# U as seven block products instead of eight in a fused attention kernel

## The diff under test

For all images but the first, U is computed as seven products of halves in the scheme that the scores already use: the four sums of G's blocks (S1 to S4) against xn's sums T1 to T4, which were so far read by the scores alone. The blocks of U, called W11, W12, W21 and W22, now come out of running sums in one PSUM bank: ScalarE copies that bank out at a stage of the sum, and VectorE adds another bank to the copy. W12 is read from the bank itself. A21 of G is used for the first image alone. The split sums of G and the split M share one SBUF buffer (ms_hi, ms_lo); both are kept in DRAM, and each is loaded back once an image, 2 MB a time. The moments of the next image come after V's splits instead of between them.

```diff
+        def u_left(part, name, k, kk):
+            at = k * GW + kk * P
+            if name in SUMS:
+                return (ms_hi, ms_lo)[part][:, SUMS[name], at:at + P]
+            return g_block(part, name)[:, at:at + P]
...
+                if at_start(b):
+                    sp.wait_ge(s_gslo, len(SUMS))
+                    sp.dma_start(sums_dram[0], tv_hi[:, 0:KC, :].bitcast(F32)).then_inc(s_sstore, 16)
+                    sp.dma_start(sums_dram[1], tv_lo[:, 0:KC, :].bitcast(F32)).then_inc(s_sstore, 16)
+                else:
+                    sp.wait_ge(s_up[3], KH * b)
+                    sp.dma_start(ms_hi[:].bitcast(F32), m_dram[0]).then_inc(s_mload, 16)
+                    sp.dma_start(ms_lo[:].bitcast(F32), m_dram[1]).then_inc(s_mload, 16)
...
+                if has_next:
+                    sp.wait_ge(s_v, NT * b + NT)
+                    if at_start(b):
+                        sp.wait_ge(s_sstore, 32)
+                    sp.dma_start(ms_hi[:].bitcast(F32), sums_dram[0]).then_inc(s_sload, 16)
+                    sp.dma_start(ms_lo[:].bitcast(F32), sums_dram[1]).then_inc(s_sload, 16)
...
-            def u_turn(b, kk, i):
-
-                if kk == 0 and i == 0:
+            def u_product(b, kk, number, bank, left, rhs, start):
+
+                for k in range(KH):
+                    last = three(ps[:, 4 * kk + bank, :], u_left(0, left, k, kk), u_left(1, left, k, kk),
+                                 right(x_hi, tv_hi, rhs, k), right(x_lo, tv_lo, rhs, k),
+                                 start and k == 0, k == KH - 1, adds=not start)
+                last.then_inc(s_up[number], 1)
...
+            def u1(b, kk):
+                if kk == 0:
                     pe.wait_ge(s_xlo, KC * b + KC)
...
+                results_out(b, 4 * kk + 1)
+                u_product(b, kk, 1, 1, "A11", "B11", True)
+
+            def u2(b, kk):
+                u_product(b, kk, 2, 0, "A12", "B21", True)
+
+            def u6(b, kk):
+                if kk == 0:
+                    pe.wait_ge(s_sload, 32 * b)
+                    pe.wait_ge(s_tlo, 8 * b + KH * RIGHT["T2"] + KH)
+                pe.wait_ge(s_a1, KH * b - KH + kk + 1)
+                u_product(b, kk, 6, 1, "S2", "T2", False)
+
+            def u7(b, kk):
+                results_out(b, 4 * kk + 2)
+                u_product(b, kk, 7, 2, "S3", "T3", True)
+
+            def u5(b, kk):
+                pe.wait_ge(s_a12, KH * b - KH + kk + 1)
+                u_product(b, kk, 5, 1, "S1", "T1", False)
+
+            def u3(b, kk):
+                pe.wait_ge(s_a125, KH * b - KH + kk + 1)
+                u_product(b, kk, 3, 1, "S4", "B22", False)
+
+            def u4(b, kk):
+                if kk == 0:
+                    pe.wait_ge(s_tlo, 8 * b + 8)
+                pe.wait_ge(s_raw, 14 * b + RAW["W22", kk])
+                u_product(b, kk, 4, 2, "A22", "T4", False)
+
+            def score_half(b, p, kk, number, acc, left, rhs, start):
+
+                if p == 0:
+                    pe.wait_ge(s_ulo, 14 * b + SPLIT[left, kk])
+                last = three(acc, left_tile(up_hi, left, kk, p), left_tile(up_lo, left, kk, p),
+                             right(x_hi, tv_hi, rhs, kk), right(x_lo, tv_lo, rhs, kk),
+                             start and kk == 0, kk == KH - 1, adds=not start)
+                if kk == KH - 1:
+                    last.then_inc(s_prod[number], 1)
...
-                    for i in range(4):
-                        u_turn(b, kk, i)
+                u1(b, 0)
+                u2(b, 0)
+                u6(b, 0)
+                u7(b, 0)
+                u5(b, 0)
+                u1(b, 1)
+                u2(b, 1)
+                u3(b, 0)
+                u6(b, 1)
+                u4(b, 0)
+                u7(b, 1)
+                u5(b, 1)
                 p1(b, 0)
-                p7(b, 0)
+                u3(b, 1)
+                u4(b, 1)
+                p7_half(b, 0, 0)
+                p2_half(b, 0, 0)
+                p7_half(b, 0, 1)
                 p6(b, 0)
-                p2(b, 0)
+                p1(b, 1)
+                p2_half(b, 0, 1)
                 p5(b, 0)
...
+            def w_copy(b, kk, product, made, bank, name, half):
+
+                act.wait_ge(s_up[product], KH * b - KH + kk + 1)
+                if name == "W21":
+                    act.wait_ge(s_out_a[kk], 16 * 2 * b)
+                nc.scalar.activation(raw_of(name, kk), ps[:, 4 * kk + bank, :], ACT.Identity,
+                                     bias=u_bias[:, kk + KH * half:kk + KH * half + 1]).then_inc(made, 1)
+
...
+            def u_stage(b):
+                w_copy(b, 0, 1, s_a1, 1, "W11", 0)
+                split_left(b, "A11", 0)
+                w_copy(b, 0, 6, s_a12, 1, "W21", 1)
+                w_copy(b, 0, 5, s_a125, 1, "W22", 1)
+                split_left(b, "A22", 0)
+                w_copy(b, 1, 1, s_a1, 1, "W11", 0)
+                split_left(b, "A11", 1)
+                split_left(b, "S3", 0)
+                w_copy(b, 1, 6, s_a12, 1, "W21", 1)
+                split_left(b, "S1", 0)
+                split_left(b, "S2", 0)
+                split_left(b, "A12", 0)
+                w_copy(b, 1, 5, s_a125, 1, "W22", 1)
+                split_left(b, "S4", 0)
+                split_left(b, "A22", 1)
+                copy_s1(b, 0)
+                split_left(b, "S3", 1)
+                split_left(b, "S2", 1)
+                split_left(b, "S1", 1)
+                split_left(b, "A12", 1)
+                split_left(b, "S4", 1)
...
+            def w_block(b, name, kk, product, copied, bank):
+
+                dve.wait_ge(s_up[product], KH * b - KH + kk + 1)
+                dve.wait_ge(copied, KH * b - KH + kk + 1)
+                nc.vector.tensor_tensor(raw_of(name, kk), ps[:, 4 * kk + bank, :], raw_of(name, kk),
+                                        ALU.add).then_inc(s_raw, 1)
+
...
+            def sum3(b, kk):
+
+                dve.wait_ge(s_up[3], KH * b - KH + kk + 1)
+                dve.wait_ge(s_raw, 14 * b + RAW["W11", kk])
+                if kk == 1:
                     dve.wait_ge(s_out_b, 16 * KC * b)
...
+                nc.vector.scalar_tensor_tensor(out=raw_of("S3", kk), in0=ps[:, 4 * kk + 1, :],
+                                               scalar=u_bias[:, kk:kk + 1], in1=raw_of("W11", kk), op0=ALU.add,
+                                               op1=ALU.subtract, reverse1=True).then_inc(s_raw, 1)
...
+            def u_stage(b):
+                w11(b, 0)
+                split_left(b, "A11", 0)
+                w22(b, 0)
+                split_left(b, "A22", 0)
+                w11(b, 1)
+                split_left(b, "A11", 1)
+                sum3(b, 0)
+                sum1(b, 0)
+                sum2(b, 0)
+                split_left(b, "S3", 0)
+                split_left(b, "S1", 0)
+                split_left(b, "S2", 0)
+                w21(b, 0)
+                sum4(b, 0)
+                split_left(b, "A12", 0)
+                w22(b, 1)
+                split_left(b, "S4", 0)
+                split_left(b, "A22", 1)
+                sum3(b, 1)
+                sum1(b, 1)
+                sum2(b, 1)
+                split_left(b, "S3", 1)
+                split_left(b, "S2", 1)
+                w21(b, 1)
+                split_left(b, "S1", 1)
+                split_left(b, "A12", 1)
+                sum4(b, 1)
+                split_left(b, "S4", 1)
...
+                split_v(b, 4)
+                split_v(b, 5)
+                split_pt(b, 5)
+                split_v(b, 6)
+                split_v(b, 7)
                 if has_next:
-                    moments(b + 1, 0)
-                split_pt(b, 5)
-                split_v(b, 4)
-                if has_next:
-                    moments(b + 1, 1)
-                split_v(b, 5)
+                    for k in range(KC):
+                        moments(b + 1, k)
                 split_pt(b, 6)
-                if has_next:
-                    moments(b + 1, 2)
-                split_v(b, 6)
-                if has_next:
-                    moments(b + 1, 3)
-                split_v(b, 7)
                 split_pt(b, 7)
                 if has_next:
```

More of the change, by code:

```diff
@@ L21 @@
 LEFT = {name: n for n, name in enumerate(("A11", "A12", "A22", "S1", "S2", "S3", "S4"))}
-SPLIT = {name: n + 1 for n, name in enumerate(("A22", "S1", "A11", "S3", "S2", "A12", "S4"))}
-RAW = {name: n + 1 for n, name in enumerate(("S1", "S3", "S2", "S4"))}
+RAW = {made: n + 1 for n, made in enumerate((
+    ("W11", 0), ("W22", 0), ("W11", 1), ("S3", 0), ("S1", 0), ("S2", 0), ("W21", 0), ("S4", 0),
+    ("W22", 1), ("S3", 1), ("S1", 1), ("S2", 1), ("W21", 1), ("S4", 1)))}
+SPLIT = {name: n + 1 for n, name in enumerate((
+    ("A11", 0), ("A22", 0), ("A11", 1), ("S3", 0), ("S1", 0), ("S2", 0), ("A12", 0), ("S4", 0),
+    ("A22", 1), ("S3", 1), ("S2", 1), ("S1", 1), ("A12", 1), ("S4", 1)))}
+PLAIN = {name: n for n, name in enumerate(("A11", "A12", "A22"))}
```

(167 more changed lines are left out.)

90 lines of the change are left out of this document (37 added, 53 removed).

## The program it belongs to

```python
xn = group_norm(x, gn_gamma, gn_beta)          # 32 groups
q = conv1x1(xn, wq, bq).reshape(B, C, H * W)
k = conv1x1(xn, wk, bk).reshape(B, C, H * W)
v = conv1x1(xn, wv, bv).reshape(B, C, H * W)
scale = C ** (-0.5)
energy = jnp.einsum('bci,bcj->bij', q, k) * scale
attn = jax.nn.softmax(energy, axis=-1)
out = jnp.einsum('bij,bcj->bci', attn, v).reshape(B, C, H, W)
out = conv1x1(out, wp, bp)
return out + x
```

## Where the time went without the edit

| what | value |
|---|---|
| time, median of 3 runs | 2060.16 us |
| the profiled execution's own time | 2060.21 us |
| its span, first to last instruction | 2058.4 us |
| TensorE (PE) busy | 2048.4 us, 100% of the span |
| VectorE (DVE) busy | 1552.7 us, 75% |
| ScalarE (ACT) busy | 759.3 us, 37% |
| moved by DMA | 239.46 MB, mean 116 GB/s |
| granted TensorE clock | 1.000 of full speed |

### Profiler output for the unedited kernel

The page is one execution under the profiler, slowest core; times in us unless marked ns, Lnnn a source line. Parts: engine busy times, 40 slices in busy tenths (PEclk is TensorE's granted clock), DMA queues, the critical chain, the costliest instruction groups (busy, mean ns, idle before and its releaser), DMA issues.

```text
span 2058.4 us, 26573 instructions
## 1 busy us (share of the span) xinstructions
PE 2048.4 (100%) x8930; PEld 1675.7 (81%) x8930; DVE 1552.7 (75%) x2736; ACT 759.3 (37%) x1133; POOL 20.3 (1%) x41
## 2 busy tenths in 40 slices
PE   9999999999999999999999999999999999999999
PEld 5888888888888888888888888888888888888887
DVE  8686877968778687786868878687796877868772
ACT  2233434334342443424334243342433434244340
POOL 0000000000000000000000000000000000000000
PEclk9999999999999999999999999999999999999999
DMA  3431533325243352433515324153332524325143
GB/s 124 144 121 66 175 108 111 113 85 175 87 124 100 104 167 75 144 102 103 156 66 163 119 85 142 61 173 112 102 122 74 182 91 121 103 94 176 36 134 113
DMA packets 173384, 239.46 MB, mean 116 GB/s; under 512 B 15664, under 2 KB 146736, under 8 KB 173360
## 3 DMA queue, kind: packets, MB, share of 16 engines
q1 hardware_dynamic: 171968, 236.00, 36.5%
q10 hardware_dynamic: 1392, 3.15, 0.4%
HBM read 138.42 MB, written 100.66 MB: 116 GB/s over the span
## 4 chain that ended last, share of the span: by engine, by line
PE 64%; DVE 15%; DMA 12%; SPq 5%; issue 3%; ACT 0%; DVEq 0%; ACTq 0%
PE ps L372 21%; PE ps L374 21%; PE ps L373 21%; DMA scratch<-blocks_out 11%; DVE blocks_out L938 6%; SPq L279 5%; DVE bn L760 2%; DVE tv_lo L949 2%; DVE up_lo L944 2%; DVE prob L931 1%; DVE ps L913 1%; DMA w_pt<-wp_t 1%; PE ps L558 1%; DVE max_part L903 0%; ACT tv_hi L639 0%
## 5 line engine op out<-in xcount | busy, mean ns | idle before, releaser
L372 PE MATMUL ps<-up_hi,tv_hi 128*128 128x512 f32 x1024 | 400.0, 391 | 3.3 <-DVE tv_lo L949 3.1
L373 PE MATMUL ps<-up_lo,tv_hi 128*128 128x512 f32 x1024 | 398.5, 389 | 0.0
L374 PE MATMUL ps<-up_hi,tv_lo 128*128 128x512 f32 x1024 | 398.5, 389 | 0.0
L938 DVE STREAM_TRANSPOSE blocks_out<-prob 128x1024 f32<-128x1024 f32 x128 | 159.4, 1245 | 99.7 <-DMA scratch<-blocks_out 94.5
L372 PEld LDWEIGHTS ps<-up_hi,tv_hi 128*128 128x128 f32 x1024 | 192.2, 188 | 48.6 <-DVE tv_lo L949 9.2
L374 PEld LDWEIGHTS ps<-up_hi,tv_lo 128*128 128x128 f32 x1024 | 192.2, 188 | 40.3
L373 PEld LDWEIGHTS ps<-up_lo,tv_hi 128*128 128x128 f32 x1024 | 192.2, 188 | 39.5
L635 ACT ACTIVATE up_hi<-blocks_in 128x1024 fp32r<-128x1024 f32 x128 | 135.6, 1059 | 222.7 <-DMA blocks_in<-scratch 222.7
L372 PE MATMUL ps<-m_hi,x_hi 128*128 128x512 f32 x512 | 201.0, 393 | 1.2 <-ACT prob L625 0.9
L372 PE MATMUL ps<-x_hi,g_hi 128*128 128x512 f32 x512 | 199.6, 390 | 0.0
L374 PE MATMUL ps<-m_hi,x_lo 128*128 128x512 f32 x512 | 199.4, 389 | 0.0
(11 more groups left out here) (112 smaller groups left out, 3091.6 us busy)
## 6 DMA issues: line engine op xcount, KB each, us to landing
scratch<-blocks_out SPq DMA_DIRECT2D x512, 128.0 KB, 2.9
blocks_in<-scratch SPq DMA_DIRECT2D x128, 512.0 KB, 3.3
x_in<-x SPq DMA_DIRECT2D x62, 512.0 KB, 5.4
res<-x SPq DMA_DIRECT2D x64, 256.0 KB, 3.7
blocks_in<-x SPq DMA_DIRECT2D x64, 256.0 KB, 3.7
out<-res SPq DMA_DIRECT2D x64, 256.0 KB, 2.6
out<-blocks_in SPq DMA_DIRECT2D x64, 256.0 KB, 2.5
w_k<-wk ACTq DMA_DIRECT2D x4, 256.0 KB, 4.8
```

The source lines that it names most:

```text
L372: nc.tensor.matmul(acc, left_hi, right_hi, start=start, stop=False, skip_group_check=adds)
L373: nc.tensor.matmul(acc, left_hi, right_lo, start=False, stop=False, skip_group_check=adds)
L374: return nc.tensor.matmul(acc, left_lo, right_hi, start=False, stop=stop, skip_group_check=adds)
L938: nc.vector.transpose(blocks_out[:].rearrange("p (q t a) -> p t q a", q=NQ, t=NT), prob[:, n % 2, :].rearrange("p (t q a) -> p t q a", q=N ...
```

## On the chip

Faster: a run takes 1.3% less time than it did.

| | before | after |
|---|---|---|
| median time | 2059.94 us (4 runs, 2058.98 to 2060.34) | 2033.69 us (4 runs, 2033.54 to 2034.17) |
| ratio | | 0.9872, 95% interval 0.9857 to 0.9886 |
| span of the profiled execution | 2058.4 us | 2032.0 us |
| matmuls | 8930 | 8750 |

The kernel takes 26.3 us less. That is two thirds of what 180 matmuls at 0.227 us are worth, 40.8 us.

The account below looks back on a forecast made before the run. The prediction took TensorE, busy for practically the whole span, to bound the kernel. Its terms summed as 2060 - 41 + 13 - 3 = 2029 us, range 2018 to 2046.

Parts of the forecast that it names:

- the main term: In the U stages of 15 images, 12 of 96 matmuls dropped: 180 x 0.227 = 41 us off.
- The late waits of the U stage: Late in each U stage, two TensorE waits among score products: 0.9 us an image, 13 us in all.
- The credit for V's splits: Between V and the matmuls after it: 3 us less, because V's splits now come ahead of the moments.
- The loads: Extra 4 MB an image, after the U and V products, readers tens of us away: given nothing.
- strongest way to slower: Sums' 2 MB ahead of residual rows delays T's splits that U needs: 60 us, about 2085 us; slower 0.08.

## Looking back

### Why the prediction was right, and which terms were mis-sized

**What bounds the kernel, and the main term: right.** The prediction took TensorE as the bound and gave 41 us to the 180 matmuls at 0.227 us. With 180 matmuls of that size added again, at the head of the U stages, and nothing else undone, the changed kernel took 2077.03 us, 42.1 us more and 0.8% above the kernel before. This is the main cause of the outcome: 180 matmuls fewer on the engine that sets the time, worth 40.8 us, of which waits that the change brought kept back some 14. The Trainium skill, in "TensorE: Matmul & The Clock Gate", section "Back-to-back issue gap", gives some 131 ns a matmul for a stream of pairs of weight load and 512-column matmul, as this kernel's is, and N / 2.4 + 2.5 ns, about 216 ns, for an isolated one. The trace's pace is 227 ns, and the measurement decides. By the page's two figures the term would be an estimated 23.6 or 38.9 us.

**The late waits of the U stage: the places right, the size short.** The prediction named two places among the score products at the end of a U stage: TensorE waiting for VectorE's split of S3, and for ScalarE's copy ahead of S1 x T1. It gave them 0.9 us an image, 13 us. They are there in all 15 images, and the U stages lose 1.25 us an image, 18.7 us. The waits proper were close: 0.61 us where 0.4 to 0.7 was forecast, and 0.32 us where 0.3 was, in the image shown. What was left out is that behind each matmul that waited the next one starts 0.11 us late, and a loss of 0.09 us at a third place. With another score product moved ahead of the one that waits for S3, and the copy moved ahead of the last split, the work being the same, the kernel took 2021.70 us, 13.2 us less.

**The credit for V's splits: right in kind, less than half in size.** The prediction took back 3 us, because VectorE now makes V's splits ahead of the next image's moments; 3.1 us is the idle time that the kernel before shows for matmuls waiting on V's splits. The prediction called these score matmuls; they are O's, of the probabilities' parts with V's, and the term itself treats them so. Between starts of matmuls these waits were 7.1 us, because the idle time of a row begins only when the overlapping matmul ahead has ended, and it leaves out the late start of the matmul behind. With the moments put back between the splits the waits returned, 7.4 us in the trace, and the kernel took 2043.54 us.

**The loads: right for the reloads, wrong for the one store.** The prediction gave the 4 MB that are loaded back in each image nothing. Without these loads the kernel took 2035.53 us, the same ratio to the kernel before within the interval. Its strongest way to slower, the sums' load holding the residual rows and so T's splits, didn't come: in the timeline T's last split ends 1.6 us into the U stage after the change, as before. (Its price of 60 us on top of 2029 would be 2089 us, not 2085.) But the mechanism that it feared, a large transfer ahead of small ones that are waited for, did strike at a place that the prediction didn't look at. In the first image the sums of G are stored, 2 MB ahead of the first tile's transposed blocks, and VectorE waited 6.35 us for those to leave its buffer. The blocks were sent 3.45 us later, because SyncE's program waits with the store until the sums are split, and took 4.1 us longer to land. That reached TensorE as 3.2 us between V and O of that image; with the store left out as well as the loads those waits were gone, and the kernel's ratio to the kernel before was 0.9858 in place of 0.9875, worth 3.5 us. The Trainium skill, "DMA: Bandwidth & Descriptors", section "Queues, rings and completion order", states that each DMA engine takes the descriptors of one ring in ring order; the trace agrees, in that the blocks, issued from 72.89 us on, 0.48 us after the store's second half, held VectorE to 80.61 us.

**The sum.** Predicted: 41 less 13 plus 3, so 31 us and 2029 us. Measured: 26.3 us and 2033.69 us, inside the range of 2018 to 2046. The traces put the difference at 5.7 us more in the U waits, 3.7 us in the first image and the first U stage, and 0.6 us at the start, against 4.1 us more from V's splits and 1.5 us between scores and V, which nothing here explains. The close sum owes something to errors that cancel, which is luck.

### What to carry to other kernels

When TensorE sets the time, price a saved matmul at the distance between two starts, and then write the new order of work as three columns of times, one an engine, from the durations in the rows: the two waits that cost most here could be found so, and moving two steps took 13 us more off. Sum lost time by the distances between starts and not by the idle column, which hid 0.27 us of each 0.7 us wait. A large transfer is free or dear by what stands behind it, in its queue and in the program that issues it: 4 MB in every image cost nothing measurable, 2 MB once cost some 3.5 us.

### What the runs showed of the hardware that was not expected

The two waits of TensorE for V's splits in the first image sometimes cost more than their length. Both kernels below have them, of about 2.1 and 0.8 us between 123 and 129 us. These are windows of the changed kernel (us, busy time and count of PE, PEld, DVE, ACT and POOL, granted clock, DMA share, GB/s):

```profile
123.00:127.00 4.00, 2.08 (x9) 1.35 (x8) 4.00 (x7) 2.52 (x4) 0.00 (x0) 1.00 0.94 304
127.00:135.00 8.00, 7.32 (x32) 5.72 (x32) 3.45 (x5) 1.06 (x1) 0.00 (x0) 1.00 0.66 246
```

and of the kernel with the moments put back:

```profile
123.00:127.00 4.00, 2.01 (x8) 1.07 (x7) 4.00 (x6) 2.23 (x4) 0.00 (x0) 1.00 0.96 328
127.00:135.00 8.00, 7.43 (x21) 5.46 (x20) 3.19 (x5) 1.35 (x2) 0.00 (x0) 0.57 0.63 231
```

In the second the granted clock falls to 0.57 over the window, and 21 matmuls fit where 32 did. Its timeline shows their pace:

```profile
129.89 0.63 PE L427 MATMUL ps<-up_hi,tv_lo 128*128 128x512 f32 x1
130.32 0.63 PE L425 MATMUL ps<-up_hi,tv_hi 128*128 128x512 f32 x1
130.75 0.63 PE L426 MATMUL ps<-up_lo,tv_hi 128*128 128x512 f32 x1
```

0.43 us between starts, against 0.227: the lower of the clock's two levels, 1.2 GHz in place of 2.4. The 0.2 us lost on each of 12 matmuls are 2.4 us.

The fall is not rare here. Over the same window of 127 to 135 us the granted clock is 0.79 in the kernel with the matmuls put back, 0.81 in the one with the two steps moved and 0.83 in the one without the reloads. So four of the five traces that have the wait of 2.1 us show a fall, which begins within 1.5 us of the end of that wait; the changed kernel's own trace shows none, and what decides it is not shown. Between V and O of the first image TensorE loses 3.2 us in the trace without the fall and 4.2 to 6.2 us in those with it, though the waits themselves differ between these traces too. In the kernel before and in the one without the store, which have no such wait, the window's granted clock is 1.00. Waits of under 1 us once in an image, late in the U stages, were followed by no fall.
